# Degrees counted in the tiles' layout, small tables kept in SBUF, fewer transfers ahead of the stores of pass 1, half of the projection ahead of the gate

## The chip, the cores and the metric

One core of one Trainium2 chip. The metric is the time of one execution in device microseconds (us): for this kernel the time from the first to the last instruction of its one core and a little around it. "TensorE" is PE in the rows, "VectorE" DVE, "ScalarE" ACT, "GpSimd" POOL, "SyncE" SP; SPq and POOLq are the sequencers of the last two, which issue DMAs.

## What is computed

A graph layer on x (50000 nodes x 256, f32), with 25000 directed edges (src, dst, weight), dst sorted. Cut to what matters:

```
xn  = layernorm(x)
deg = segment_sum([ew, 1], [dst, self]);  dinv = rsqrt(deg)
gcn(h, W, b) = segment_sum((h @ W)[src] * dinv[src] * ew * dinv[dst], dst) + b     (with self loops)
t1  = 0.9 * gcn(xn, W1, b1) + 0.1 * xn
t2  = 0.9 * gcn(t1, W2, b2) + 0.1 * t1
mix = (q @ context) * sigmoid(gelu(layernorm(xn) @ Wg1 + bg1) @ Wg2 + bg2) @ Wproj + bproj
                 (context = softmax over all nodes of k, times v, per head; q, k, v from xn)
x   = x + t2 + mix
out = x + lns(layernorm(x))      (the log-domain linear layer: sign * exp(log(sum |x||w|)) + bias)
```

## The kernel before

The 50000 rows are cut into 98 tiles (TILES) of 512 rows: 128 partitions x 4 rows (ROWS), the last one overlapping its neighbour. Edges lie as 128 x 196 (EC), two columns a tile. Four passes go over all tiles, each a `Block` with one hand-written program per engine; the engines run freely, ordered by semaphores only (`after(engine, sem, value)` is a wait). `walk(engine, step)` calls `step` for every tile: the first four unrolled, a loop of 22 rounds of four, the rest unrolled. Inside `step`, `a.ahead(k)` is the tile k further on, so the order of the calls in `step` is the order of an engine's queue, and buffers are rings of 2 or 4 tiles (`a.b`, `a.u`).

- **Setup** (L180 on): the degrees of the nodes are counted as a product of one-hot matrices. VectorE splits each dst into a high and a low digit (base LO = 391, L330 to L345), makes two one-hot columns an edge chunk (L353, L354), TensorE sums 196 products of 128x391 (L459). deg becomes dinv (L379 to L388), a table 128 x 391 in node order, stored to DRAM as dinv_d (L285). The edge table info (src, dst, dst as float, weight; 8 numbers for a tile) goes to DRAM as info_d, and the weights are prepared (L396 to L417).
- **Pass 1**, names g_ (L519 to L747): layernorm statistics (VectorE), the roots by `pow` on GpSimd (L583), xn (ScalarE, L716), transposes (TensorE L197), high and low fp32r parts, products pPQ with the weights (TensorE L203, L701), g_qs (ScalarE L734) and g_h (VectorE L660, L662) scaled by the tile's degrees g_dv, stored as q_d and h1_d. GpSimd gathers dinv of the edges' dst (L597) and forms their coefficients g_c (L590). SyncE's queue per tile: load x (L524), load g_dv (L530), load g_info (L532, which waits for g_c of an older tile), store the roots st_d (L537) and r_d (L539), store q_d (L548) and h_d (L550).
- **Pass 2**, names k_ (L750 on): xn again from x and the roots loaded back (L783), keys, exponentials, the sums of the softmax context; messages of the edges: GpSimd gathers rows of q_d (L832), ScalarE and VectorE scale them, TensorE sums those of equal dst (pC), GpSimd scatters the sums into h1_d by two accumulating DMAs a tile (L844). SyncE loads x, roots, info, coefficients, rows of dst (L782 to L792) and stores xth, xtl and k_xb (L798 to L804).
- **Pass 3**, names m_ (L1084 on): from xth and xtl the hidden layer pH, scaled to hpre (VectorE L1253, by r_d broadcast as m_hscale), gelu (ScalarE L1406), hid_s as high part (L1409) and low part (L1258), the gate product pGt (TensorE L1358, L1359), tanh (ScalarE L1414), yT = gate times pO (VectorE L1264), its parts yTh (ScalarE L1418) and yTl (VectorE L1268), the projection pZ (TensorE L1340, L203) and the join with h1 and the squared degrees m_dd (GpSimd L1195, VectorE L1279). Gathers (L1175) and scatters (L1187) again, into agg_d.
- **Pass 4**, names f_ (L1427 on): the second layernorm and the log-domain layer. The change does not touch it.

The few lines that a sentence does not say, TensorE's and VectorE's order in pass 3:

```
edge_sums(a)                            # TensorE: pC
pe.wait_ge(hid_lo, a.t + 1)             # then the gate, then the projection of the tile before
...
scale_hidden(a)                         # VectorE: hpre
alike(a.ahead(1))                       # the edge masks m_same
rest_of_hidden(a)                       # hid_s, low part
rest_of_messages(a.ahead(1))
gated(a)                                # yT
join(a.ahead(-1), 0)
rest_of_gated(a)                        # yTl
```

Of the kernel before, what the change touches and what calls it, by code (L numbers as in the profile page):

```python
# [14 lines left out]
P, ROWS = 128, 4  # L15
# [13 lines left out]
LO = -(-NODES // P)  # L29
PAD = NODES  # L30
SPARE = LO * P
SCRATCH_ROWS = SPARE + 2 * P + P
HW = D + 8
# [66 lines left out]
def build_gps(nc, x, src, dst, edge_weight, W1, b1, W2, b2, Wqkv, Wproj, bproj, ln_g, ln_b,  # L100
# [7 lines left out]
    with ExitStack() as ctx:  # L108
# [25 lines left out]

        dinv_d = dram("dinv_d", (P * LO, 1))
        info_d = dram("info_d", (P, TILES, INFO))
        drow_d = dram("drow_d", (EC * P,))
        c1_d = dram("c1_d", (P, TILES, 2))
# [4 lines left out]
        st_d = dram("st_d", (TILES, P, 12))  # L143
# [18 lines left out]
        gsum, esum = sb("gsum", [P, 2, D]), sb("esum", [P, 2])  # L162

# [53 lines left out]
        with ExitStack() as s0:  # L217
# [14 lines left out]
            info = sb0("info", [P, TILES, INFO])  # L232
            dstT = ring0("dstT", 2, [P, P])
            hi, lo, fix, hi_i = sb0("hi", [P, EC]), sb0("lo", [P, EC]), sb0("fix", [P, EC]), sb0("hi_i", [P, EC], i32)
            iota_hi, iota_lo = sb0("iota_hi", [P, P]), sb0("iota_lo", [P, LO])
            UN = 4
            oneh, onel = ring0("oneh", UN, [P, P]), ring0("onel", UN, [P, LO])
            deg, dpos, dinv = sb0("deg", [P, LO]), sb0("dpos", [P, LO]), sb0("dinv", [P, LO])
            droot, dsq = sb0("droot", [P, LO]), sb0("dsq", [P, LO])
# [8 lines left out]
            info_r, dstT_p, dstT_r, kept = sem("info_r"), sem("dstT_p"), sem("dstT_r"), sem("kept")  # L248
# [5 lines left out]
            def _(sp):  # L254
# [24 lines left out]
                sp.wait_ge(info_r, 1)  # L279
                sp.dma_start(info_d.rearrange("p t f -> p (t f)"), info[:, :, :].rearrange("p t f -> p (t f)")).then_inc(kept, 16)  # L280
# [4 lines left out]
                sp.dma_start(dinv_d.rearrange("(p c) a -> p (c a)", c=LO), dinv[:, :]).then_inc(kept, 16)  # L285
                sp.wait_ge(kept, 16 * 6)

            @block.gpsimd
            def _(pool):
# [4 lines left out]
                pool.iota(iota_lo[:, :], [[1, LO]], base=0, channel_multiplier=0, allow_small_or_imprecise_dtypes=True).then_inc(setup_pool, 1)  # L294
# [30 lines left out]
            def _(dve):  # L325
# [3 lines left out]
                ch = Chain(dve, dve_steps, 19, 0)  # L329
# [3 lines left out]
                ch.link(v.tensor_scalar(hi_i[:, :], dstf[:, :], 1.0 / LO, -0.5, ALU.mult, ALU.add))  # L333
                ch.now()
                ch.link(v.tensor_copy(hi[:, :], hi_i[:, :]))
                ch.now()
                ch.link(v.scalar_tensor_tensor(lo[:, :], hi[:, :], -float(LO), dstf[:, :], ALU.mult, ALU.add))
                ch.now()
                v.tensor_scalar(fix[:, :], lo[:, :], float(LO) - 0.5, None, ALU.is_gt)
                ch.link(v.tensor_scalar(hi_i[:, :], lo[:, :], -0.5, None, ALU.is_lt))  # L340
                ch.now()
                ch.link(v.tensor_tensor(fix[:, :], fix[:, :], hi_i[:, :], ALU.subtract))
                ch.now()
                ch.link(v.tensor_tensor(hi[:, :], hi[:, :], fix[:, :], ALU.add))
                ch.link(v.scalar_tensor_tensor(lo[:, :], fix[:, :], -float(LO), lo[:, :], ALU.mult, ALU.add))  # L345
                ch.now()
# [19 lines left out]
                dve.wait_ge(src_in, 32)  # L366
                v.tensor_copy(info[:, :, 0:2].bitcast(i32), by_pair(src_i))
                v.tensor_copy(info[:, :, 2:4].bitcast(i32), by_pair(dst_i))
                v.tensor_copy(info[:, :, 4:6], by_pair(dstf))
                v.tensor_copy(info[:, :, 6:8], by_pair(ew_all)).then_inc(info_r, 1)  # L370

                dve.wait_ge(deg_sum, 1)
                ch.link(v.tensor_scalar(deg[:, :], pB[:, 0:LO], 1.0, None, ALU.add))
# [5 lines left out]
                ch.link(v.reciprocal(dinv[:, :], droot[:, :]))  # L379
# [1266 lines left out]
```

## Time and profile before

| | us |
|---|---|
| median of 3 runs | 3562.14 (3562.02 to 3564.8) |
| the profiled execution | 3564.51 |
| its span, first to last instruction | 3562.8 |
| granted TensorE clock, mean over the span | 0.982 of full speed |

| busy share of the span | PE | weight loads | DVE | ACT | POOL |
|---|---|---|---|---|---|
| | 91% | 76% | 77% | 60% | 54% |

| stage | us of the span |
|---|---|
| setup, up to the first product of pass 1 | 0 to 197 |
| pass 1 | 197 to 983 |
| pass 2 | 998 to 1858 |
| pass 3 | 1887 to 2913 |
| pass 4 | 2930 to 3562 |

The shares are averages over stages with different limits; a row of a stretch inside one stage says more. In a timeline row the first number is the start in us from the span's start, the second the duration, and the bracket at the end the idle time of the engine before it with what ended it. A wait row gives the idle time of an engine ahead of one line's instructions by what released it: total us, times, longest. Matmuls are pipelined, so their rows overlap.

### The profile page before, as it was taken

To read this page: it belongs to the slowest core of one execution; us is meant where nothing else is said; L and a number is where in the kernel's file an instruction comes from. 1 tells how busy PE (TensorE), PEld (TensorE's weight loads), DVE (VectorE), ACT (ScalarE), POOL (GpSimd) and SP (SyncE) were. 2 spreads that over 40 slices of the span, in tenths; PEclk is the share of its full clock that TensorE was granted. 3 is DMA by queue.
4 is the path that set the end of the run, shared out by engine and by line. 5 is a ranking of instruction groups with operands and counts; after the bars stand their busy time and mean duration, and the time that the engine had idled before them with its cause. 6 is when DMAs were issued, how large, how long until landed. Compare 5 with 4: busy or idle time off the path is not lost. (4 is left out here: it accounts for less than half of the span.)

```text
span 3562.8 us, 69895 instructions
## 1 busy us (share of the span) xinstructions
PE 3226.6 (91%) x17502; PEld 2718.1 (76%) x17502; DVE 2759.4 (77%) x7623; ACT 2132.1 (60%) x4024; POOL 1908.6 (54%) x1795
## 2 busy tenths in 40 slices
PE   8778888988979999999997999999999969999998
PEld 4467777777768888888886777777777757777777
DVE  8866666677668888888866777777777769999997
ACT  0055555555568888888863554545545447777776
POOL 0044444444446665666654555555555547777776
PEclk9889999999989999999998999999999989999999
DMA  1056666666589999999988999999999976777775
GB/s 43 8 163 198 199 198 198 198 205 201 191 276 321 319 316 316 318 322 318 317 247 278 294 294 291 295 294 294 294 292 296 293 221 226 248 248 248 248 248 183
DMA packets 467775, 887.02 MB, mean 249 GB/s; under 512 B 188661, under 2 KB 266422, under 8 KB 467726
## 3 DMA queue, kind: packets, MB, share of 16 engines
q1 hardware_dynamic: 386190, 781.92, 65.0%
q0 software_dynamic: 81536, 104.53, 14.7%
q8 instruction: 20, 0.33, 0.0%
q14 instruction: 29, 0.24, 0.0%
HBM read 470.27 MB, written 415.95 MB: 249 GB/s over the span
## 5 line engine op out<-in xcount | busy, mean ns | idle before, releaser
L1187 POOL DMA_INDIRECT agg_d<-m_comb,m_rowi x196 | 323.1, 1649 | 406.0 <-DMA agg_d<-m_comb,m_rowi 361.5
L844 POOL DMA_INDIRECT h_d<-k_comb,k_rowi x196 | 315.7, 1611 | 294.3 <-DMA h_d<-k_comb,k_rowi 160.9
L583 POOL TENSOR_TENSOR g_roots<-g_ve,minus_half 128x8 f32<-128x8 f32 x98 | 163.9, 1672 | 513.7 <-DVE g_ve L633 513.7
L1486 POOL TENSOR_TENSOR f_x2b<-f_x,ffnb_row 128x256 f32<-128x256 f32 x392 | 357.3, 940 | 134.8 <-issue 72.4
L1584 PE MATMUL f_pA<-wabsT,f_absx 128*128 128x256 f32 x1568 | 370.5, 379 | 0.0
L734 ACT ACTIVATE g_qs<-g_pPQ,g_dv 128x256 f32<-128x256 f32 x392 | 183.6, 468 | 303.7 <-DMA h_d<-g_h 246.2
L968 PE MATMUL k_pG<-k_xn,k_en 128*128 128x256 f32 x1568 | 354.8, 379 | 1.4 <-ACT k_en L1058 1.4
L1584 PEld LDWEIGHTS f_pA<-wabsT,f_absx 128*128 128x128 f32 x1568 | 297.6, 190 | 41.9
L203 PE MATMUL g_pPQ<-wpq_hi,g_xTh 128*128 128x512 f32 x784 | 320.3, 409 | 0.0
L968 PEld LDWEIGHTS k_pG<-k_xn,k_en 128*128 128x128 f32 x1568 | 290.3, 190 | 37.1 <-ACT k_en L1058 1.6
L203 PE MATMUL g_pPQ<-wpq_lo,g_xTh 128*128 128x512 f32 x784 | 312.7, 399 | 0.0
L203 PE MATMUL g_pPQ<-wpq_hi,g_xTl 128*128 128x512 f32 x784 | 311.2, 397 | 0.0
L662 DVE SCALAR_TENSOR_TENSOR g_h<-g_qs,g_dv,g_pPQ 128x256 f32<-128x256 f32 x392 | 188.2, 480 | 134.8 <-ACT g_qs L734 132.4
L716 ACT ACTIVATE g_xn<-g_xt,g_roots 128x256 f32<-128x256 f32 x392 | 232.7, 595 | 36.3 <-DVE g_r L646 36.3
L1264 DVE SCALAR_TENSOR_TENSOR m_yT<-m_gT,m_pO 128x1024 f32<-128x1024 f32 x98 | 119.7, 1221 | 171.4 <-issue 166.2
L1175 POOL DMA_INDIRECT m_xg<-h_d,m_info x196 | 204.9, 1045 | 76.3 <-issue 58.2
L832 POOL DMA_INDIRECT k_xg<-q_d,k_info x196 | 201.8, 1029 | 65.4 <-issue 59.7
L597 POOL DMA_INDIRECT g_dvd<-dinv_d,g_info x196 | 193.0, 984 | 62.5 <-issue 62.5
L203 PE MATMUL m_pZ<-wproj_hi,m_yTh 128*128 128x256 f32 x784 | 220.0, 281 | 0.0
L203 PE MATMUL m_pZ<-wproj_lo,m_yTh 128*128 128x256 f32 x784 | 219.7, 280 | 0.0
L203 PE MATMUL m_pZ<-wproj_hi,m_yTl 128*128 128x256 f32 x784 | 219.5, 280 | 0.0
L1015 ACT ACTIVATE k_xn<-k_xt,k_roots 128x256 f32<-128x256 f32 x392 | 212.6, 596 | 8.6 <-DMA k_roots<-st_d 8.6
(251 smaller groups left out, 9579.9 us busy)
## 6 DMA issues: line engine op xcount, KB each, us to landing
h_d<-g_h SPq DMA_DIRECT2D x98, 528.0 KB, 5.5
m_h<-h_d SPq DMA_DIRECT2D x98, 528.0 KB, 4.8
g_xt<-in_x SPq DMA_DIRECT2D x98, 512.0 KB
q_d<-g_qs SPq DMA_DIRECT2D x98, 512.0 KB, 4.4
k_xt<-in_x SPq DMA_DIRECT2D x98, 512.0 KB
xth_d<-k_xTh SPq DMA_DIRECT2D x98, 512.0 KB, 4.5
xtl_d<-k_xTl SPq DMA_DIRECT2D x98, 512.0 KB, 5.4
agg_d<-k_xb SPq DMA_DIRECT2D x98, 512.0 KB, 6.1
```

The source lines that it names most:

```text
L203: last = te.matmul(result, left(k, l), right(k, r), start=start and k == 0 and n == 0, stop=stop and k == 1 and n == len(PASSES) - 1)
L597: pool.indirect_dma_start(dvd[a.u][:, c:c + 1], None, dinv_d[:, :], where).then_inc(dvd_in, 16)
L662: v.scalar_tensor_tensor(h1[a.b][:, r, 0:D], qs[a.b][:, r, :], dv[a.u][:, r:r + 1], pPQ[:, r, 0:D], ALU.mult, ALU.add).then_inc(h_r, 1)
L716: done = a_.activation(xn[a.b][:, r, :], xt[a.u][:, r, :], ACT.Identity, bias=roots[a.u][:, 2 * ROWS + r:2 * ROWS + r + 1], scale=roots[a. ...
L832: pool.indirect_dma_start(xg[a.u][:, c, :], None, q_d[:, :], where).then_inc(g_in[a.u], 16)
L844: pool.indirect_dma_start(h1_d[:, :], where, comb[a.b][:, c, :], None, compute_op=ALU.add).then_inc(scattered, 16)
L968: last = te.matmul(pG[:, c, :], en[a.b][:, r, c * P:(c + 1) * P], xn[a.u][:, r, :], start=r == 0, stop=r == ROWS - 1)
L1015: last = a_.activation(xn[a.u][:, r, :], xt[a.u][:, r, :], ACT.Identity, bias=roots[a.u][:, 2 * ROWS + r:2 * ROWS + r + 1], scale=roots[a. ...
L1175: pool.indirect_dma_start(xg[a.u][:, c, :], None, h1_d[:, :], where).then_inc(g_in[a.u], 16)
L1187: pool.indirect_dma_start(agg2_d[:, :], where, comb[a.b][:, c, :], None, compute_op=ALU.add).then_inc(scattered, 16)
L1486: last = pool.tensor_tensor(x2b[a.b][:, r, :], x2[a.u][:, r, :], ffnb_row[:, :], ALU.add)
L1584: last = te.matmul(halves(pA)[:, r, :], absx[a.b][:, k, r * P:(r + 1) * P], wabsT[:, k, :], start=False, stop=r % 2 == 1 and k == 1)
```

## The change

- **Setup.** The degree table takes the tiles' layout: 392 columns (COLS = 98 x 4), number 4t + r of partition p being row r of tile t. The digits of a dst come from two rounds (base 4, then base 128) and two more operations; a table gidx holds the place of each dst in the new layout for the gathers. dinv lies in SBUF as dv_all, is stored to dinv_d for the gathers only, and two small loads bring the overlapping rows of the last tile back into it (L291, L292). dd_all is its square. info_all, dv_all, dd_all and st_all stay in SBUF for the kernel's whole run; info_d, c1_d and st_d are gone.
- **Pass 1.** SyncE loads x and stores q_d and h_d, nothing else. GpSimd copies g_dv (L594) and g_info (L601) out of the tables and the roots into st_all (L587), and writes the coefficients into info_all. r2 of all tiles stays in SBUF, is transposed at the end of the pass by TensorE, copied by ScalarE and stored once, in the order of the rows.
- **Pass 2.** The roots and info with the coefficients come by copies on GpSimd behind the gathers; SyncE loads x and the dst rows.
- **Pass 3.** The same for info and for m_dd (a copy of dd_all); hpre is one plain product without the reordering of rows; TensorE runs the projection of half a tile ahead of the gate and of the other half behind it, and VectorE joins the first half ahead of yT.

SyncE, its first tiles of pass 1, before (in a row: line, DMA, what is written, from what, shape):

```order
L524 DMA g_xt<-in_x 128x1024
L530 DMA g_dv<-dinv_d 128x4
L532 DMA g_info<-info_d 128x8
L537 DMA st_d<-g_roots 128x12
L539 DMA r_d<-g_r 128x4
L548 DMA q_d<-g_qs 128x1024
L550 DMA h_d<-g_h 128x1056
```

and with the change, from the end of the setup on:

```order
L287 DMA dinv_d<-dv_all 128x392
L291 DMA dv_all<-dinv_d 84x4
L292 DMA dv_all<-dinv_d 44x4
L218 UNCONDITIONAL_BRANCH
L541 UNCONDITIONAL_BRANCH
L546 DMA g_xt<-in_x 128x1024 x6
L555 DMA q_d<-g_qs 128x1024
L557 DMA h_d<-g_h 128x1056
```

The four small transfers between the load of x and the two stores are gone, and the setup has two loads more at its end.

GpSimd, one tile of pass 1, before and with the change:

```order
L583 TENSOR_TENSOR g_roots<-g_ve,minus_half 128x8
L590 TENSOR_TENSOR g_c<-g_info,g_dvd 128x2
L597 DMA g_dvd<-dinv_d,g_info 128x1 x2
```

```order
L582 TENSOR_TENSOR g_roots<-g_ve,minus_half 128x8
L609 TENSOR_TENSOR info_all<-g_info,g_dvd 128x2
L616 DMA g_dvd<-dinv_d,g_info 128x1 x2
L594 COPY g_dv<-dv_all 128x4
L601 COPY g_info<-info_all 128x8
L587 COPY st_all<-g_roots 128x12
```

Three copies stand behind the gathers of each tile.

TensorE around the gate product of one tile in pass 3, before (m_pC is the sum of the edges, m_pZ the projection of the tile before):

```order
L1329 MATMUL m_pC<-m_msg_hi,m_same 128x256
L1330 MATMUL m_pC<-m_msg_lo,m_same 128x256
L1358 MATMUL m_pGt<-m_hid_s,wg2s_hi 128x512
L1359 MATMUL m_pGt<-m_hid_s,wg2s_lo 128x512
...
L1340 MATMUL m_pZ<-c_parts,ones 128x512
L203 MATMUL m_pZ<-wproj_hi,m_yTh 128x256
```

and with the change:

```order
L1368 MATMUL m_pC<-m_msg_hi,m_same 128x256
L1369 MATMUL m_pC<-m_msg_lo,m_same 128x256
L1378 MATMUL m_pZ<-c_parts,ones 128x512
L204 MATMUL m_pZ<-wproj_hi,m_yTh 128x256
L204 MATMUL m_pZ<-wproj_lo,m_yTh 128x256
L204 MATMUL m_pZ<-wproj_hi,m_yTl 128x256
...
L1397 MATMUL m_pGt<-m_hid_s,wg2s_hi 128x512
L1398 MATMUL m_pGt<-m_hid_s,wg2s_lo 128x512
...
L1378 MATMUL m_pZ<-c_parts,ones 128x512
```

13 matmuls of the projection moved from behind the gate to ahead of it.

The diff, cut to its core:

```diff
@@ setup, SyncE
-                sp.wait_ge(info_r, 1)
-                sp.dma_start(info_d..., info...).then_inc(kept, 16)
...
-                sp.dma_start(dinv_d.rearrange("(p c) a -> p (c a)", c=LO), dinv[:, :]).then_inc(kept, 16)
+                sp.dma_start(dinv_d.rearrange("(p c) a -> p (c a)", c=COLS), dinv).then_inc(dinv_out, 16)
+                sp.wait_ge(dinv_out, 16)
+                by_row = dinv_d.rearrange("(p c) a -> p (c a)", c=COLS)
+                sp.dma_start(dv_all[REPEAT:P, TILES - 1, :], by_row[0:P - REPEAT, COLS - ROWS:COLS]).then_inc(tail_in, 16)
+                sp.dma_start(dv_all[0:REPEAT, TILES - 1, :], by_row[P - REPEAT:P, COLS - 2 * ROWS:COLS - ROWS]).then_inc(tail_in, 16)
+                sp.wait_ge(tail_in, 32)
@@ setup, VectorE (digits() is the eight operations of before, L333 to L345)
+                digits(quad, lo, dstf, ROWS, 0.375)
+                digits(tile_of, hi, quad, P, 0.4980)
+                ch.link(v.scalar_tensor_tensor(lo[:, :], tile_of[:, :], float(ROWS), lo[:, :], ALU.mult, ALU.add))
+                ch.link(v.scalar_tensor_tensor(quad[:, :], hi[:, :], float(COLS), lo[:, :], ALU.mult, ALU.add))
+                ch.link(v.tensor_copy(gidx[:, :], quad[:, :]))
...
+                dve.wait_ge(tail_in, 32)
+                v.tensor_tensor(dd_all[:, :, :], dv_all[:, :, :], dv_all[:, :, :], ALU.mult)
                 dve.wait_ge(setup_pe, 1)
@@ pass 1, SyncE
                 def step(a):
                     load_x(a.ahead(4))
-                    load_small(a.ahead(3))
-                    store_roots(a.ahead(1))
                     store(a.ahead(-1))
...
+                sp.wait_ge(r2T_r, 1)
+                sp.dma_start(r2_d[:, :], r2T[:, :]).then_inc(r2_out, 16)
                 store(At(24, 1))
-                sp.wait_ge(c1_r, TILES)
-                sp.dma_start(c1_d..., c1...).then_inc(c1_out, 16)
@@ pass 1, GpSimd
+                def keep_roots(a):
+                    pool.wait_ge(norm_r, a.t + 1)
+                    pool.tensor_copy(of_pair(st_all, a.t), roots[a.u][:, :]).then_inc(st_kept, 1)
+                def of_degrees(a):
+                    after(pool, h_r, ROWS * (a.t - 3))
+                    pool.tensor_copy(dv[a.u][:, :], of_pair(dv_all, a.t)).then_inc(dv_r, 1)
+                def of_edges(a):
+                    after(pool, c1_r, a.t - 3)
+                    pool.tensor_copy(info[a.u][:, :], of_pair(info_all, a.t)).then_inc(info_r, 1)
...
                     tile_roots(a.ahead(3))
                     coefs(a.ahead(-1))
                     gathers(a)
+                    of_degrees(a.ahead(1))
+                    of_edges(a.ahead(1))
+                    keep_roots(a)
@@ pass 1, TensorE, at the end
+                for r in range(ROWS):
+                    last = te.transpose(pT[0:TILES, 0, r * P:(r + 1) * P], r2[:, :, r], ident[:, :])
@@ pass 2, GpSimd (of_edges waits for row_r and mlo_r of tile t - 3, of_roots for xn_r)
                     scatters(a.ahead(-1))
                     gathers(a.ahead(3))
+                    of_roots(a.ahead(3))
+                    of_edges(a.ahead(4))
@@ pass 2, SyncE
                 def step(a):
                     load_tile(a.ahead(3))
-                    load_pair(a.ahead(4))
                     store(a)
@@ pass 3, GpSimd
                     scatters(a.ahead(-1))
                     gathers(a.ahead(3))
-                    squares(a)
+                    of_degrees(a)
+                    of_edges(a.ahead(4))
@@ pass 3, VectorE
-                    by_row = [w[:, :].rearrange("p (r n) -> p r n", r=ROWS) for w in (hpre, pH)]
-                    v.tensor_tensor(by_row[0], by_row[1], hscale[a.u][:, :].rearrange("p (n r) -> p r n", r=ROWS), ALU.mult).then_inc(hpre_r, 1)
+                    v.tensor_tensor(hpre[:, :], pH[:, :], hscale[a.u][:, :], ALU.mult).then_inc(hpre_r, 1)
...
                     rest_of_messages(a.ahead(1))
+                    join(a.ahead(-1), 0)
                     gated(a)
-                    join(a.ahead(-1), 0)
                     rest_of_gated(a)
@@ pass 3, TensorE
                     edge_sums(a)
+                    projection(a.ahead(-1), 0)
                     pe.wait_ge(hid_lo, a.t + 1)
...
-                    projection(a.ahead(-1))
+                    projection(a.ahead(-1), 1)
```

## Rows read from the trace of the kernel before

**Rows 1.** Windows of passes 1 to 3: each engine's busy us (x instructions), PEclk, DMA share, GB/s

```profile
300.00:950.00 650.00, 580.87 (x2917) 474.24 (x2916) 451.08 (x1621) 375.54 (x813) 308.85 (x324) 0.99 0.61 200
1100.00:1700.00 600.00, 600.00 (x3443) 531.16 (x3442) 490.98 (x1448) 485.64 (x1100) 361.49 (x275) 1.00 1.02 318
1900.00:2800.00 900.00, 816.47 (x4671) 704.00 (x4669) 688.53 (x1647) 451.21 (x696) 485.93 (x433) 1.00 1.00 295
```

**Rows 2.** Waits of the engines, 300 to 970 us: total us, times, longest

```profile
ACT g_qs L734 <- DMA h_d<-g_h: 214.4, 72, 4.7
```

**Rows 3.** Waits of SyncE's queue, 300 to 970 us

```profile
SPq L532 <- POOL g_c L590: 267.2, 82, 4.3
```

**Rows 4.** Timeline of one tile of pass 1: start, us, engine, line, instruction

```profile
306.41 0.19 POOL L590 TENSOR_TENSOR g_c<-g_info,g_dvd 128x2 f32 x1
...
306.77 0.33 SPq L532 DMA_DIRECT2D g_info<-info_d  x1
...
308.99 0.33 SPq L550 DMA_DIRECT2D h_d<-g_h  x1
...
314.64 0.47 ACT L734 ACTIVATE g_qs<-g_pPQ,g_dv 128x256 f32<-128x256 f32 x1 [2.38 <-DMA h_d<-g_h]
```

**Rows 5.** Timeline of TensorE over one tile of pass 1

```profile
310.00 1.09 PE L197 MATMUL g_pT<-ident,g_xn 128*128 128x128 f32 x8 [1.45 <-ACT g_xn L716]
...
315.36 0.28 PE L701 MATMUL g_pPQ<-s_parts,ones 128*128 128x256 f32 x1
315.48 0.39 PE L203 MATMUL g_pPQ<-wpq_hi,g_xTh 128*128 128x512 f32 x1
...
316.88 0.27 PE L701 MATMUL g_pPQ<-s_parts,ones 128*128 128x256 f32 x1
317.36 1.09 PE L197 MATMUL g_pT<-ident,g_xn 128*128 128x128 f32 x8 [0.21 <-ACT g_xn L716]
```

**Rows 6.** Timeline of VectorE in the setup: first digit operation, first one-hot operation

```profile
13.28 0.26 DVE L333 TENSOR_SCALAR i_hi_i<-i_dstf 128x196 int32<-128x196 f32 x1
...
15.80 0.29 DVE L353 TENSOR_SCALAR i_oneh<-i_iota_hi,i_hi 128x128 f32<-128x128 f32 x1
```

**Rows 7.** Waits of SyncE's queue, 150 to 300 us

```profile
SPq L217 <- DMA dinv_d<-i_dinv: 1.9, 1, 1.9
```

**Rows 8.** Timeline of GpSimd in pass 2: first scatters of two tiles in a row

```profile
1408.71 1.63 POOL L844 DMA_INDIRECT h_d<-k_comb,k_rowi  x1 [2.69 <-DVE k_rowi L888]
...
1417.32 1.63 POOL L844 DMA_INDIRECT h_d<-k_comb,k_rowi  x1 [2.48 <-DVE k_rowi L888]
```

**Rows 9.** Timeline of GpSimd at the start of pass 3

```profile
1882.38 1.01 POOL L1175 DMA_INDIRECT m_xg<-h_d,m_info  x1 [15.77 <-DMA m_drow<-drow_d]
```

**Rows 10.** Waits of the engines, 1900 to 2800 us

```profile
POOL agg_d L1187 <- DMA agg_d<-m_comb,m_rowi: 324.1, 84, 5.5
...
PE m_pGt L1358 <- DVE m_hid_s L1258: 82.7, 85, 1.8
```

**Rows 11.** Timeline of pass 3, from one gate product to the next

```profile
2406.67 0.50 PE L1358 MATMUL m_pGt<-m_hid_s,wg2s_hi 128*128 128x512 f32 x1 [0.91 <-DVE m_hid_s L1258]
...
2409.26 1.22 DVE L1264 SCALAR_TENSOR_TENSOR m_yT<-m_gT,m_pO 128x1024 f32<-128x1024 f32 x1 [1.74 <-issue]
...
2413.69 1.06 DVE L1253 TENSOR_TENSOR m_hpre<-m_pH,m_hscale 128x512 f32<-128x512 f32 x1
...
2416.29 0.69 DVE L1258 TENSOR_TENSOR m_hid_s<-m_hid,m_hid_s 64x512 fp32r<-64x512 f32 x1
...
2417.04 0.50 PE L1358 MATMUL m_pGt<-m_hid_s,wg2s_hi 128*128 128x512 f32 x1 [0.97 <-DVE m_hid_s L1258]
```

**Rows 12.** Instructions by line: count, ns min/median/max, first and last start, shapes

```profile
L1253 DVE TENSOR_TENSOR m_hpre<-m_pH,m_hscale x98: 1050/1066/1077, 1894.4 to 2899.9; 128x512 f32<-128x512 f32 x98
...
L906 DVE TENSOR_TENSOR k_xTl<-k_pT,k_xTh x196: 673/683/692, 995.9 to 1847.5; 128x512 fp32r<-128x512 f32 x196
...
L1195 POOL TENSOR_TENSOR m_dd<-m_dv x98: 195/209/949, 1900.3 to 2897.2; 128x4 f32<-128x4 f32 x98
```

More of the change, by code:

```diff
@@ L823, in _, with of_edges @@
             def _(pool):
+                def of_edges(a):
+                    if not a.live():
+                        return
+                    after(pool, row_r, a.t - 3)
+                    after(pool, mlo_r, a.t - 3)
+                    pool_waits_done(pool)
+                    pool.tensor_copy(info[a.u][:, :], of_pair(info_all, a.t)).then_inc(info_r, 1)
                 def gathers(a):
@@ L832, in gathers, with of_roots @@
                         pool.indirect_dma_start(xg[a.u][:, c, :], None, q_d[:, :], where).then_inc(g_in[a.u], 16)
+                def of_roots(a):
+                    if not a.live():
+                        return
+                    after(pool, xn_r, a.t - 3)
+                    pool_waits_done(pool)
+                    pool.tensor_copy(roots[a.u][:, :], of_pair(st_all, a.t)).then_inc(roots_r, 1)
                 def scatters(a):
@@ L848, in step @@
                     gathers(a.ahead(3))
+                    of_roots(a.ahead(3))
+                    of_edges(a.ahead(4))
+                for u in range(3):
+                    of_roots(At(0, u))
+                for u in range(4):
+                    of_edges(At(0, u))
                 for b in range(2):
@@ L913, in rest_of_messages @@
                     for c in range(2):
-                        last = v.scalar_tensor_tensor(msg_lo[a.b][:, c, :], xg[a.u][:, c, :], c1[a.u][:, c:c + 1],
+                        last = v.scalar_tensor_tensor(msg_lo[a.b][:, c, :], xg[a.u][:, c, :], info[a.u][:, 6 + c:7 + c],
                                                       msg_hi[a.b][:, c, :].bitcast(f32), ALU.mult, ALU.subtract)
@@ L1166, in _, with of_edges @@
             def _(pool):
+                def of_edges(a):
+                    if not a.live():
+                        return
+                    after(pool, row_r, a.t - 3)
+                    after(pool, mlo_r, a.t - 3)
+                    pool_waits_done(pool)
+                    pool.tensor_copy(info[a.u][:, :], of_pair(info_all, a.t)).then_inc(info_r, 1)
                 def gathers(a):
@@ L1199, in step @@
                     gathers(a.ahead(3))
-                    squares(a)
+                    of_degrees(a)
+                    of_edges(a.ahead(4))
+                for u in range(4):
+                    of_edges(At(0, u))
                 for u in range(3):
@@ L1331, in edge_sums, with projection @@
                     last.then_inc(comb_p, 1)
-                def projection(a):
+                def projection(a, half):
                     if not a.live():
@@ L1382, in _ @@
                 walk(pe, step)
[L1383 removed]
+                projection(At(24, 1), 0)
+                projection(At(24, 1), 1)
             @block.scalar
```

235 lines of the change are left out of this document (105 added, 130 removed).

## The prediction

> **What bounds the kernel now.** I read the views from the whole to the single tile: the busy time of the engines in a stretch from the middle of each of the passes 1, 2 and 3, then the waits in that stretch, then the timeline of one or two tiles in it. The profiled execution took 3564.5 us (span 3562.8); the median of the runs is 3562.1, so what I sum against the first is lowered by 2.4 at the end. A measurement of this kernel tells about 0.2% (7 us) from no change.
>
> [rows 1] show three different limits. In pass 1 TensorE is busy 580.9 of 650 us, in pass 2 600.0 of 600, in pass 3 816.5 of 900, with the clock at 0.99 to 1.00 in all three. A tile is 36, 50 and 54 TensorE instructions in these passes, so the counts give 8.02 us a tile in pass 1 (81 tiles) and 8.71 in pass 2; the tile shown in [rows 11] takes 10.37 in pass 3. Pass 2 is TensorE's alone: there only fewer or shorter matmuls would help, and the change touches none.
>
> Pass 1 is not TensorE's. [rows 2]: ScalarE stood still 214.4 us ahead of g_qs (72 times) for the landing of the store h_d of an earlier tile, whose buffer g_qs or the tile beside it must reuse. Why the store is late stands in [rows 3]: SyncE's queue waited 267.2 us in 82 times, 3.3 us a tile, at L532 for g_c of GpSimd. L532 is the load of g_info, a load for a tile three ahead, and q_d and h_d are queued behind it. [rows 4] show one such tile in order: g_c starts at 306.41, then the info load issues at 306.77, two small stores follow, h_d only issues at 308.99, and the next tile's g_qs starts at 314.64 after 2.38 us of waiting for that store. So the load that holds the queue is ended by GpSimd, GpSimd by this tile's statistics, and those by the transposes that ScalarE is late for: a loop through four engines.
>
> What TensorE needs for a tile is read from [rows 5]: transposes at 310.00, the last product of that tile at 316.88; the rows at 315.36 and 315.48 show that such a one holds TensorE for 0.12 us, so the tile is 7.00 us of work, and the next transposes came at 317.36, 7.36 after the first.
>
> Pass 3 is a loop of latencies. [rows 11] go from one gate product m_pGt to the next: m_pGt at 2406.67; yT (after the tanh on ScalarE) 2.59 later; then yTh on ScalarE, yTl, a coefficient and a join on VectorE, and hpre at 2413.69, 4.43 after yT; the low part of hid_s 2.60 later, after gelu and its rounding on ScalarE and the edge masks on VectorE; m_pGt at 2417.04, 0.75 later. That is 10.37 in all, VectorE or ScalarE at work in all of it but the hand-overs. TensorE waits for hid_s at m_pGt, 82.7 us in 85 times [rows 10], 0.97 us a tile, and the projection m_pZ lies nowhere in that loop.
>
> **The change part by part.**
>
> *Pass 1, store queue.* SyncE loses the loads of g_dv and g_info and the stores of st_d and r_d, four issues of about 0.35 us a tile and the wait on GpSimd. q_d and h_d then issue when they are written. The store of the tile in [rows 4] would have issued about 2 us or more earlier, against the 2.38 that g_qs waited. What ends next is TensorE's 7.00: 98 x (8.02 - 7.00) = 100 us. Bounds: the 7.00 is the floor of the same matmuls; at the other end the tile stays at 7.36 as in [rows 5], where the wait for the store was short, and the gain is 65. I take 100, since a tile that ran at 7.36 still had TensorE waiting at its end for ScalarE, behind a late g_qs.
>
> *Pass 1, GpSimd.* Three copies a tile take the place of the DMAs. The nearest row is the small product m_dd of pass 3, 0.21 us [rows 12]; three are 0.6 us a tile, behind the coefficients and the gathers. GpSimd's work was 308.9 us for 81 tiles, 3.8 a tile [rows 1]; 4.4 of 7.0 still fit, and g_dv is copied for a later tile. Cover: GpSimd's idle time. If that failed, g_qs would wait for g_dv by at most these 0.6 us, 59 us in all; this lies within the second rival.
>
> *Setup.* A second round of digits: the first, eight operations, takes from 13.28 to 15.80 [rows 6], 2.5 us or 0.32 each; two more operations and a copy of the same shape add 1.0. Then the tail: dinv_d must land (1.9 us, [rows 7]), two tiny loads must follow, and a product of two tables waits for them ahead of the weights' copies, on VectorE and on the path to pass 1. I take 4 us (bounds 2 and 6, one to three landings of that length). Together +7.5, from 5 to 10. The 196 one-hot products keep their shape, 392 columns for 391.
>
> *Pass 2.* Copies of roots and of info (0.4 us a tile, [rows 12]) on GpSimd. They go behind the gathers, where GpSimd idles 2.5 us ahead of the next scatter [rows 8]. The info copy waits for msg_lo of the next tile, as SyncE's load did; behind it on GpSimd stands only this tile's scatter. TensorE is the bound, so the shorter SyncE queue brings nothing: 0. If the cover failed, a scatter would be 0.4 later, which ScalarE's buffers take up for a time only; the bound is 98 x 0.4 = 39 us, and I hold it unlikely with 2.5 us of idle.
>
> *Ends of the passes.* The last transposes of r and one store: +1 at the end of pass 1. Pass 2 starts with fewer loads: -0.5. In pass 3 the first gathers waited 15.8 us for the edge rows [rows 9] behind small loads on the queue; they now need only a copy from SBUF, but the matrix chain in front of the first tile is nearly as long: -3.
>
> *Pass 3, hpre.* With r kept in row order, hpre reads and writes in one run. [rows 12]: it takes 1066 ns strided, and the contiguous operation on the same 128x512 with one operand in PSUM takes 683. It lies on the loop: 0.38 a tile, 98 x 0.38 = 37 us. Bounds 0 and 37; I take 37.
>
> *Pass 3, projection.* Half of m_pZ goes ahead of m_pGt, into the 0.97 us that TensorE waits, and the join ahead of yT, into time that VectorE is idle. TensorE finishes earlier what nobody on the loop waits for. I take 0. TensorE's own floor is 10.37 - 0.97 = 9.40, under the 9.99 that the loop then has.
>
> A rule weighed against this: the row of m_dd [rows 12] has a median of 209 and a maximum of 949 ns, so GpSimd at times waits for something in a small operation. The Trainium skill, "SBUF — State Buffer", section "SBUF: two separate sides", says that VectorE and GpSimd share a pair of ports as an exclusive lock, held for a whole instruction; so each new copy could hold VectorE up, too. By the trace I take 0 for it, since the long one of a pair is VectorE's, which blocks GpSimd; by the rule at its worst, one copy of 0.2 us a tile on VectorE's loop in pass 3, the sum would be 20 us higher.
>
> **Sum:** -100 + 7.5 + 0 + 1 - 0.5 - 3 - 37 = -132; 3564.5 - 132 = 3432.5, and against the median **3430 us** (3.7% less).
>
> **The rivals.**
>
> *B, pass 1 stops at 7.36.* For it: that period is the one seen with the store hardly late; GpSimd's copies come on top. Against it: TensorE's work is 7.00 there. The gain falls by 98 x 0.36 = 35: 3465.
>
> *C, pass 3 falls to TensorE.* If moving the projection shortened the loop too, TensorE's 9.40 would be the tile: 98 x 0.59 = 58 more, 3372. Against it: no step of the loop waits for m_pZ.
>
> *D, pass 3 does not move.* The DMA queues are busy 1.00 of the time there [rows 1], and GpSimd waits 3.9 us a tile for the landing of its scatters [rows 10]; if these set the pace, hpre's 0.38 turns into waiting and 37 us are lost: 3467. Against it: pass 2 had 1.02 and 318 GB/s where pass 3 has 295, and the change takes small loads off. At 1.02 the tile would be 10.17, half the gain.
>
> *E, slower: the scatters of pass 2.* One scatter to the next takes 8.61 us there, as long as TensorE's tile [rows 8]. The stores of xth and xtl move ahead, past a wait on SyncE, and may now fall on the scatter's landing. If the chain became as long as in pass 3 (10.37), pass 2 would lose 98 x 1.66 = 163 us and the kernel end at 3593, 0.9% slower. It decides from 1.35 us a tile on, a chain of 10.06. For it: DMA at 1.02. Against it: GpSimd idles 2.5 us in each chain, and the bytes only fall. The Trainium skill, "DMA: Bandwidth & Descriptors", section "Queues, rings and completion order", says that a DMA engine takes turns between queues packet by packet; by that a burst of stores stretches a scatter rather than stopping it. No run here shows that yet.
>
> *F, the change does not do what it says:* the projection half is such a part in my sum already (0); this is within the chance of the forecast.
>
> **How the numbers follow.** Forecast .59; B .16; D .12; B and D together .03 (3502); C .04; E .04; .02 for a part of E that cancels the gain. The range leaves out C, E and B with D: its low end is the forecast less 25 (setup at 5 gives 2.5, the starts of the passes 5, and 0.18 us a tile of what C would give another 17), 3405; its high end takes in B or D (3467) with setup at 10 and 10 us of copies that show, 3480. Faster by over 0.2%: all but E and the last, .94; same .02; slower .04.
>
> **What would show it.** Pass 1: SyncE no longer waits on GpSimd, g_qs not for h_d, and TensorE's share is near 1.00 at 7.0 us a tile; wrong if it stands at 7.3 or more. Pass 2: 8.7 a tile, TensorE at 600 of 600. Pass 3: hpre at 0.68, a tile near 10.0, TensorE still waiting for hid_s, some 0.6; wrong if the tile is 10.3 or 9.4. Setup: the first product of pass 1 some 7 us later. The forecast is wrong as a whole if pass 1 gives less than 60 us.

## The result, and the profile after

The changed kernel takes 3416.03 us (median of 4 runs, 3413.61 to 3416.13) against 3562.08 before: ratio 0.9587, 95% interval 0.9571 to 0.9604. That is 146 us less; 132 were forecast, and the range of 3405 to 3480 holds it. The span went from 3562.8 to 3414.3. By stages, cut in each trace at the first and last product g_pPQ of pass 1, the first transpose and last matmul of pass 2, and the first m_pH and last matmul of pass 3 (so pass 2 is taken from 994.1 to 1864.1 before, a little wider than the stretch given ahead):

| stage | before, us | after, us | difference | forecast |
|---|---|---|---|---|
| setup | 196.5 | 202.5 | +6.0 | +7.5 |
| pass 1 | 786.3 | 683.1 | -103.2 | -100 |
| to pass 2 | 11.3 | 15.0 | +3.7 | +0.5 |
| pass 2 | 870.0 | 865.2 | -4.8 | 0 |
| to pass 3 | 23.2 | 19.6 | -3.6 | -3 |
| pass 3 | 1025.7 | 979.3 | -46.4 | -37 |
| to the end | 649.8 | 649.5 | -0.3 | 0 |

The windows of the three passes in the changed kernel, to be held against [rows 1]:

```profile
300.00:850.00 550.00, 548.88 (x2844) 461.20 (x2843) 421.91 (x1580) 380.60 (x790) 338.65 (x552) 1.00 0.65 228
1100.00:1700.00 600.00, 600.00 (x3440) 531.33 (x3439) 488.85 (x1443) 485.10 (x1102) 417.39 (x414) 1.00 1.03 316
1850.00:2700.00 850.00, 805.03 (x4625) 695.17 (x4624) 641.98 (x1623) 436.74 (x685) 520.52 (x513) 1.00 1.00 307
```

A tile of pass 1 is still 36 matmuls, so 2844 of them in 550 us are 6.96 us a tile, with TensorE busy 548.9: it is the bound now. Pass 2 is unchanged at 8.72. In pass 3, 4625 in 850 us are 9.92 a tile.

The waits of pass 1 after, of the engines (300 to 850 us) and then of SyncE's queue:

```profile
ACT g_qs L763 <- PE g_pPQ L725: 111.2, 211, 2.0
...
ACT g_qs L763 <- POOL g_dv L594: 55.1, 32, 2.6
```

```profile
SPq L555 <- ACT g_qs L763: 394.4, 79, 5.5
```

The wait of [rows 2], g_qs for the landing of h_d, is gone: g_qs waits for its product, and at times for GpSimd's copy g_dv, which did not exist before. SyncE no longer waits for GpSimd [rows 3], but for ScalarE to fill the next rows to store.

Pass 3 from one gate product to the next, the counterpart of [rows 11]; the row of hpre, as in [rows 12]; and waits of pass 3, as in [rows 10]:

```profile
2307.59 0.50 PE L1397 MATMUL m_pGt<-m_hid_s,wg2s_hi 128*128 128x512 f32 x1 [0.53 <-DVE m_hid_s L1297]
...
2310.18 1.22 DVE L1303 SCALAR_TENSOR_TENSOR m_yT<-m_gT,m_pO 128x1024 f32<-128x1024 f32 x1 [0.95 <-issue]
...
2314.61 0.69 DVE L1292 TENSOR_TENSOR m_hpre<-m_pH,m_hscale 128x512 f32<-128x512 f32 x1
...
2316.77 0.69 DVE L1297 TENSOR_TENSOR m_hid_s<-m_hid,m_hid_s 64x512 fp32r<-64x512 f32 x1
...
2317.52 0.50 PE L1397 MATMUL m_pGt<-m_hid_s,wg2s_hi 128*128 128x512 f32 x1 [0.53 <-DVE m_hid_s L1297]
```

```profile
L1292 DVE TENSOR_TENSOR m_hpre<-m_pH,m_hscale x98: 678/684/691, 1787.6 to 2750.7; 128x512 f32<-128x512 f32 x98
```

```profile
POOL agg_d L1224 <- ACT m_comb L1441: 108.5, 33, 4.2
...
PE m_pGt L1397 <- DVE m_hid_s L1297: 45.0, 86, 0.7
POOL agg_d L1224 <- DMA agg_d<-m_comb,m_rowi: 39.0, 15, 4.8
```

The loop is 9.93 us. Gate to yT (2.59) and yT to hpre (4.43) are what they were; hpre to the low part of hid_s fell from 2.60 to 2.16, and hpre itself from 1066 to 684 ns. TensorE still waits for hid_s, 0.52 us a tile. The scatters' wait for their own landing, 324.1 us in a window of 900 before, is 39.0 in one of 850.

### The profile page after: what moved, and what is told of

It is laid out like the page before. It is cut to its first block and busy times, and to the rows that moved or that the text cites. A ratio compares the mean times of both kernels' runs of the same rounds, so it can differ in the third digit from the quotient of the medians.

```text
span 3414.3 us, 68947 instructions
## 1 busy us (share of the span) xinstructions
PE 3203.7 (94%) x17506; PEld 2717.1 (80%) x17506; DVE 2698.1 (79%) x7635; ACT 2144.2 (63%) x4025; POOL 2075.2 (61%) x2383
## 5 line engine op out<-in xcount | busy, mean ns | idle before, releaser
L1224 POOL DMA_INDIRECT agg_d<-m_comb,m_rowi x196 | 330.9, 1688 | 324.7 <-ACT m_comb L1441 118.4
L877 POOL DMA_INDIRECT h_d<-k_comb,k_rowi x196 | 339.6, 1733 | 220.6 <-ACT k_comb L1105 177.9
L858 POOL DMA_INDIRECT k_xg<-q_d,k_info x196 | 217.9, 1112 | 59.6 <-issue 59.3
L1641 ACT ACTIVATE f_xf<-f_x,f_nmr,f_rstd 128x256 f32<-128x256 f32 x392 | 203.2, 600 | 22.5 <-DVE f_nmr L1571 22.5
```

The lines of the kernel that those rows point to most:

```text
L858: pool.indirect_dma_start(xg[a.u][:, c, :], None, q_d[:, :], where).then_inc(g_in[a.u], 16)
L877: pool.indirect_dma_start(h1_d[:, :], where, comb[a.b][:, c, :], None, compute_op=ALU.add).then_inc(scattered, 16)
L1224: pool.indirect_dma_start(agg2_d[:, :], where, comb[a.b][:, c, :], None, compute_op=ALU.add).then_inc(scattered, 16)
L1641: last = a_.activation(xf[a.b][:, r, :], x2[a.u][:, r, :], ACT.Identity, bias=nmr[a.u][:, r:r + 1], scale=rstd[a.u][:, r:r + 1])
```

## The experiments

Tiles of a pass are given by the spacing of g_qs or of hpre over the tiles 10 to 90, as mean; pass 1 of the changed kernel is 6.99 by that, pass 3 9.92, and before 8.03 and 10.36. The ratios in brackets are against the kernel before, measured again beside each group of runs (medians 3551.0 to 3558.2 us). Pass 1 takes 682.2 to 683.6 us in the change and the five runs that leave it untouched, which tells how much a difference there can mean.

### What held pass 1: the wait, the transfers, or both

**Stores first in the queue of the kernel before.**

```diff
                     load_x(a.ahead(4))
-                    load_small(a.ahead(3))
-                    store_roots(a.ahead(1))
                     store(a.ahead(-1))
+                    store_roots(a.ahead(1))
+                    load_small(a.ahead(3))
```

> The kernel before with one edit: in pass 1 SyncE's queue has the stores of q_d and h_d ahead of the small stores and the small loads; all transfers and everything else stay. Queue theory (the stores were late because they stood behind the load that waits for GpSimd's g_c): pass 1 falls from 786 us to near 690 (7.0 to 7.1 us a tile), the rest stays, 3562 becomes about 3465. Traffic theory (pass 1 gained because four small transfers a tile are gone): the transfers are all there, so pass 1 stays near 786 and the time near 3562.

Measured: 3636.55 us (ratio 1.023, 1.0212 to 1.0248), pass 1 849 us, 8.93 a tile. Neither theory had this. Waits of pass 1 in this run, and its timeline over one round:

```profile
POOL g_c L590 <- DMA g_dvd<-dinv_d,g_info: 249.6, 62, 5.0
...
ACT g_qs L734 <- DMA h_d<-g_h: 147.7, 55, 3.5
```

```profile
504.30 0.20 POOL L590 TENSOR_TENSOR g_c<-g_info,g_dvd 128x2 f32 x1 [3.87 <-DMA g_dvd<-dinv_d,g_info]
...
506.43 0.36 SPq L550 DMA_DIRECT2D h_d<-g_h  x1
506.47 0.95 POOL L597 DMA_INDIRECT g_dvd<-dinv_d,g_info  x1 [0.30 <-issue]
...
508.27 1.11 SPq L539 DMA_DIRECT2D r_d<-g_r  x1
...
513.53 0.19 POOL L590 TENSOR_TENSOR g_c<-g_info,g_dvd 128x2 f32 x1 [4.42 <-DMA g_dvd<-dinv_d,g_info]
```

Turning the order round leaves each store behind the wait for g_c of the round before; and now the small stores stand behind the large ones, where r_d takes 1.11 us to issue instead of 0.36. GpSimd's g_c waits 4.0 us a tile for its gather, which leaves at the same moment as q_d and h_d (506.4) and lands 7 us later: one coefficient to the next is 9.2 us. The edit shows that the order alone is no cure; it does not tell the two theories apart.

**The wait alone, put into the changed kernel.**

```diff
                     load_x(a.ahead(4))
+                    after(sp, h_r, ROWS * a.t)
+                    after(sp, c1_r, a.t)
                     store(a.ahead(-1))
```

> The changed kernel with one edit: in pass 1 SyncE waits for the same two counts as before (g_h of an older tile, g_c of GpSimd) ahead of the stores, with no transfer added. Queue theory: the wait alone brings most of the loss back, pass 1 at 7.6 to 8.0 us a tile instead of 6.97, so 60 to 100 us, 3476 to 3516. Traffic theory: no bytes are added, pass 1 stays at 683 us and the time at 3416.

Measured: 3424.06 us (0.9629, 0.9613 to 0.9645), pass 1 691.8, 7.03 a tile: 9 us, where 60 to 100 were expected. The queue did wait, as the waits of SyncE's queue from 300 to 850 us show:

```profile
SPq L554 <- POOL info_all L611: 290.2, 57, 5.8
```

The theory that the wait by itself made the loss falls here. The engines' waits and the window of the same stretch show why it costs so little:

```profile
ACT g_qs L765 <- DMA h_d<-g_h: 89.8, 54, 2.4
```

```profile
300.00:850.00 550.00, 546.63 (x2818) 457.75 (x2817) 422.33 (x1565) 370.13 (x784) 338.18 (x547) 1.00 0.64 226
```

ScalarE waits for the landing of h_d again, 1.7 us in 54 of some 78 tiles, but TensorE is still busy 546.6 of 550 us: the late store is hidden behind TensorE's work.

**The four small transfers alone**, with dummy data, behind the stores, then ahead of them:

```diff
                     load_x(a.ahead(4))
+                    small_transfers(a)        # dv 128x4, info 128x8, st 128x12, r 512x1; ahead
                     store(a.ahead(-1))
+                    small_transfers(a)        # or here, behind
```

> The changed kernel with four small transfers a tile put back into pass 1, behind the stores and with nothing that waits for them: a load of 128x4, one of 128x8, a store of 128x12 and one of 512 single numbers, of dummy data; the result is unchanged. Queue theory: they lie in idle time of the queues (the DMA share of pass 1 was 0.65), pass 1 stays within 10 us of 683. Traffic theory: 60 to 100 us come back, 3476 to 3516.

> The changed kernel with the four dummy transfers ahead of the stores in pass 1 and no wait for g_c. Sum theory: the loop through GpSimd is not closed, so the stores are late by four issues only, 2 us, and pass 1 stays at 7.0 to 7.3 us a tile, plus 0 to 30 us, 3416 to 3446. Traffic theory (small transfers ahead of the stores delay their landing, whatever they wait for): most of the loss returns, plus 60 to 100, 3476 to 3516.

Measured: behind, 3440.50 us (0.9657, 0.9629 to 0.9685), pass 1 709.5; ahead, 3429.48 (0.9638, 0.9622 to 0.9654), pass 1 695.1. So 26 and 12 us (the four runs of the first spread from 3424.0 to 3443.9, and the profile is of the longest). The median tile stays at 6.93 in both; behind the stores 18 of 97 tiles are over 8 us, against 2 in the changed kernel. Neither is the loss of 103.

**The wait and the transfers together**, as the queue was before; and the same with each transfer cut to one row of 4 to 12 numbers:

```diff
                     load_x(a.ahead(4))
+                    after(sp, h_r, ROWS * a.t)
+                    sp.dma_start(dv_x...)     # then, behind this load:
+                    after(sp, c1_r, a.t)
+                    sp.dma_start(info_x...); sp.dma_start(st_x...); sp.dma_start(r_x...)
                     store(a.ahead(-1))
```

> The changed kernel with SyncE's whole queue of pass 1 as it was before: a dummy load of 128x4, the wait for GpSimd's g_c, a dummy load of 128x8, two dummy stores (128x12, and 512 single numbers), then q_d and h_d; the result is unchanged. The wait alone brought 9 us back and the transfers alone (behind the stores) 26. Sum theory (the wait, the issue times and the landing of the store add up to one loop, which decides only when it is longer than TensorE's 6.97): pass 1 returns to 7.7 to 8.1 us a tile, plus 75 to 105 us, about 3490 to 3520. Separate theory (the two costs are independent and the rest of the gain of pass 1 came from elsewhere, the copies in SBUF above all): plus 35, 3450.

> As the run with the whole queue (wait for g_c and four dummy transfers ahead of the stores), but each of the four moves one row of 4 to 12 numbers, so that the issue times stay and the small packets go. If the issue times on SyncE close the loop: as with the whole queue, plus 75 to 105 us. If it is the packets (1000 small ones a tile ahead of the store in the DMA queues): near the wait alone, plus 9 to 30 us, 3425 to 3446.

Measured: with the transfers 3537.29 us (0.9934, 0.9917 to 0.9950), pass 1 800.2; with the tiny ones 3502.35 (0.9839, 0.9822 to 0.9855), pass 1 767.4. All of the gain of pass 1 is given back (117 us of 103), although wait and transfers alone cost 9 and 12. So the copies in SBUF, which this run keeps, are not what gained, and the separate theory falls. Timeline of a tile with the whole queue:

```profile
502.91 0.20 POOL L626 TENSOR_TENSOR info_all<-g_info,g_dvd 128x2 f32 x1 [0.35 <-DMA g_dvd<-dinv_d,g_info]
...
505.46 0.33 SPq L559 DMA_DIRECT2D h_d<-g_h  x1
...
511.58 0.47 ACT L780 ACTIVATE g_qs<-g_pPQ,g_dv 128x256 f32<-128x256 f32 x1 [4.04 <-DMA h_d<-g_h]
```

h_d issues 2.55 us after g_c (2.58 in [rows 4], 0.99 on average with the wait alone), lands later, and g_qs waits 4.04 us for it. The median landing of h_d in pass 1, from the DMA issues of the three runs (wait alone, wait and transfers, wait and tiny transfers):

```profile
h_d<-g_h SPq DMA_DIRECT2D x78, 528.0 KB, 4.0
```

```profile
h_d<-g_h SPq DMA_DIRECT2D x68, 528.0 KB, 5.5
```

```profile
h_d<-g_h SPq DMA_DIRECT2D x70, 528.0 KB, 4.2
```

The traces show how the loop closes, and that it spans two tiles: h_d has two buffers, so a store holds up the rows of the tile after the next. In the kernel before, from the store of [rows 4], issued at 308.99, to the one two tiles on:

```profile
314.56 0.17 DVE L660 COPY g_h<-g_dv 128x4 f32<-128x4 f32 x1 [0.27 <-DMA h_d<-g_h]
...
318.10 1.40 DVE L624 BATCH_NORM_STATS2 g_stat<-g_xt 128x6 f32<-128x256 f32 x4
...
320.71 1.67 POOL L583 TENSOR_TENSOR g_roots<-g_ve,minus_half 128x8 f32<-128x8 f32 x1 [3.04 <-DVE g_ve L633]
...
322.39 0.20 POOL L590 TENSOR_TENSOR g_c<-g_info,g_dvd 128x2 f32 x1
...
324.88 0.33 SPq L550 DMA_DIRECT2D h_d<-g_h  x1
```

The store lands, VectorE fills the four rows of g_h, only then takes the statistics of a later tile, GpSimd makes their roots and then g_c, and g_c lets the next store out. The legs as means over the tiles 15 to 85, in us; "idle" is what the landed buffer waits for VectorE and g_c, behind the roots, for its gather:

| run | landing | landing to g_c | g_c to h_d | together | idle in it |
|---|---|---|---|---|---|
| before | 5.4 | 8.1 | 2.6 | 16.1 | 0.1 |
| wait alone | 3.9 | 9.2 | 1.0 | 14.1 | 1.3 |
| wait and transfers | 5.5 | 8.5 | 2.4 | 16.4 | 0.4 |
| wait and tiny transfers | 4.1 | 9.8 | 1.8 | 15.7 | 1.8 |

TensorE's work for two tiles is 13.9. Before, and with the whole queue, the loop is longer and almost without idle time: two tiles are 16.1 and 16.4, as measured (8.03 and 8.18 each). With the wait alone the loop without its idle time is 12.8, and TensorE hides it; without the wait there is no loop. The tiny transfers are another case: the loop without idle time is 13.9 there, no longer than TensorE's work, and g_c stands for its gather:

```profile
POOL info_all L626 <- DMA g_dvd<-dinv_d,g_info: 124.3, 69, 2.5
```

From g_c to the issue of the second gather is 2.2 us, its landing 5.4 and the next g_c 0.3 later, together the 7.87 of the tile: the loop on GpSimd that the run with the stores first had at 8.9, and that takes 7.03 with the wait alone. The issues were shorter, too (0.25 us instead of 0.33 to 0.38). So this run does not tell how the 117 us divide into issue times and packets; why the gather lands later in it was not tested.

### Pass 3

**hpre strided again**, with r stored in the old order:

```diff
-                    v.tensor_tensor(hpre[:, :], pH[:, :], hscale[a.u][:, :], ALU.mult)
+                    v.tensor_tensor(by_row[0], by_row[1], hscale[a.u][:, :].rearrange("p (n r) -> p r n", r=ROWS), ALU.mult)
```

> The changed kernel with r stored in the old order and hpre reading it strided again, everything else as changed. Loop theory (hpre lies on the loop through ScalarE and VectorE that sets pass 3): hpre takes 1.07 us instead of 0.68, a tile of pass 3 goes from 9.92 to 10.30, plus 37 us, 3453. TensorE theory (pass 3 gained because half of the projection fills the wait ahead of the gate): TensorE still waited 0.5 us a tile, so hpre's 0.38 changes that by less than a third, plus 0 to 12 us, 3416 to 3428.

Measured: 3449.78 us (0.9706, 0.9687 to 0.9725), pass 3 1016.2 instead of 979.3, 10.31 a tile: 36.9 us, as the loop has it (98 x 0.38 = 37).

**The projection whole behind the gate again:**

```diff
                     edge_sums(a)
-                    projection(a.ahead(-1), 0)
                     pe.wait_ge(hid_lo, a.t + 1)
...
+                    projection(a.ahead(-1), 0)
                     projection(a.ahead(-1), 1)
...
-                    join(a.ahead(-1), 0)
                     gated(a)
+                    join(a.ahead(-1), 0)
                     rest_of_gated(a)
```

> The changed kernel with the whole projection behind the gate again and the first join behind yT, as before; all else as changed. Loop theory: no step of the loop waits for the projection, pass 3 stays at 9.92 us a tile, 0 to 3 us, 3416 to 3419. TensorE theory: TensorE loses the work that filled its wait, 0.3 to 0.5 us a tile, plus 30 to 50, 3446 to 3466.

Measured: 3415.83 us (0.9598, 0.9582 to 0.9614), pass 3 980.1, 9.93 a tile. Moving half of the projection is worth nothing in this kernel.

**More copies on GpSimd:**

```diff
+                    for k in range(2):
+                        pool.tensor_copy(of_pair(more[k], a.t), of_pair(dv_all, a.t))
                     pool.tensor_copy(dv[a.u][:, :], of_pair(dv_all, a.t)).then_inc(dv_r, 1)
```

(the same ahead of the roots of pass 2 and of m_dd in pass 3).

> The changed kernel with two more copies of 128x4 a tile on GpSimd, into a spare table, ahead of g_dv in pass 1, of the roots in pass 2 and of m_dd in pass 3: 0.4 us a tile more on GpSimd in each. Cover theory: they lie in GpSimd's idle time and VectorE is not held up, 0 to 5 us in all, 3416 to 3421. Port rule at its worst (a copy holds VectorE up for as long as it takes, on the loop of pass 3): 0.2 to 0.4 us a tile of pass 3, plus 20 to 40, 3436 to 3456. Edge of the cover in pass 1 (ScalarE already waits for g_dv there, 55 us in 79 tiles, without TensorE waiting): if its slack is used up, plus 20 to 40 in pass 1 instead.

Measured: 3416.70 us (0.9617, 0.9603 to 0.9631), pass 1 682.8, pass 3 979.9. The cover holds, with 0.4 us a tile to spare, and VectorE's loop is not held up by copies there.

**The next step of the loop moved**, then the same with a semaphore of its own for the rows of dst in pass 2, then the first with the projection whole behind the gate:

```diff
                     coefs(a.ahead(1))
-                    join(a.ahead(-2), 1)
                     scale_hidden(a)
...
                     gated(a)
+                    join(a.ahead(-1), 1)
                     rest_of_gated(a)
```

> The changed kernel with one more step of the loop of pass 3 moved: the second join (0.8 us on VectorE between yTl and hpre) goes into the 1.2 us in which VectorE waits for yTh, of the tile just projected, which half 1 of the projection behind the gate has finished by then. Loop theory: the loop falls to 9.1 us, under TensorE's work, and TensorE is the bound at 9.3 to 9.4: minus 50 to 60 us, 3356 to 3366. If something else holds pass 3 at 9.9 (DMA at a share of 1.00, the scatters): 0 to minus 10, 3406 to 3416.

> As the run with the join moved, and the rows of dst in pass 2 load under a semaphore of their own, so that xn of the first tile waits for x alone. The first xn of pass 2 started 5.8 us after its load with the change and 3.6 before: minus 2 us against the run with the join alone, all of it at the start of pass 2; 0 if x itself lands as late.

> As the run with the join moved, with the whole projection behind the gate. Then half 1 is ready about 4.4 us after the gate's start instead of 2.7, so the second join ends at 5.4 and pushes yTl by 0.4: the loop is 9.5, over TensorE's 9.35: plus 10 to 20 us against the run with the join alone. If the split of the projection is worth nothing here either: 0.

Measured: the first two do not settle; six runs of each lie between 3361.4 and 3429.1, and between 3357.2 and 3428.3 (medians 3404.9 and 3399.9), so that nothing is told of the 2 us of the semaphore in the total. The profiles show the 2 us: from the last product of pass 1 to the first matmul of pass 2 it is 11.9 us against 14.1. Pass 3 by windows of 400 us, first of a run of the first kernel that took 3361.4, then of one of the second that took 3393.5, and a wait of the latter's second window:

```profile
1850.00:2250.00 400.00, 399.98 (x2310) 347.34 (x2310) 322.08 (x816) 212.93 (x342) 264.80 (x257) 1.00 1.04 324
2250.00:2650.00 400.00, 399.93 (x2314) 347.50 (x2313) 320.93 (x814) 213.71 (x343) 265.23 (x258) 1.00 1.04 325
```

```profile
1850.00:2250.00 400.00, 399.81 (x2312) 347.35 (x2312) 322.11 (x814) 212.97 (x343) 264.63 (x258) 1.00 1.04 324
2250.00:2650.00 400.00, 380.79 (x2166) 323.98 (x2165) 302.98 (x764) 199.35 (x319) 256.30 (x240) 1.00 1.00 305
```

```profile
ACT m_comb L1440 <- DMA agg_d<-m_comb,m_rowi: 68.3, 31, 3.5
```

In the fast one TensorE is busy for the whole 400 us and a tile is 9.35: what bounds is TensorE, and the DMA queues stand at 1.04 and 324 GB/s. In the other the second window falls to 380.8, and there ScalarE waits 68.3 us for the landing of scatters before it may write m_comb. So the scatters, which rival D took for the bound at 10.4, do bound pass 3 from about 9.4 us a tile on, some of the time. What tips a run was not found.

The third is steady: 3385.91 us (3384.82 to 3387.16; 0.9533, 0.9520 to 0.9546), pass 3 951.7, 9.65 a tile. It is 30 us faster than the change, and the best kernel here that holds its time. Against the first one's best run it costs 28 us of pass 3 where 10 to 20 were expected: with the join moved, the split of the projection is worth something, but the kernel with it is then at the limit of its scatters.

## Why the prediction was right, and where its steps were not

- **Pass 1, size right, reason half right.** The floor of 7.00 by TensorE's matmuls was met (6.96), and rival B, a stop at 7.36, did not come. But the step "why the store is late stands in" the wait for g_c was wrong as the sole cause: the wait alone brings 9 us, the four transfers alone 12 to 26, both 117. The loop was misread as well. The statistics ahead of g_c do not wait for late transposes; on VectorE they stand behind g_h, which waits for the landing of h_d itself, and the loop takes two tiles. The wait is the link that closes it; the landing (5.4 of 16.1 us) and the way from g_c to the issue (2.6) make it longer than TensorE's work. A sum that had taken out the wait and left the transfers would have come out nearly right too (pass 1 at 695.1), and for a reason that the forecast did not have.
- **Copies on GpSimd at nothing: right.** Two more a tile cost nothing either. In pass 1 ScalarE does wait for g_dv, 55.1 us in all, but TensorE does not wait for ScalarE.
- **Setup, 7.5, was 6.0.** The digits took from 13.08 to 19.10, 6.0 us instead of the 2.5 of [rows 6], as summed; the timeline of VectorE in the setup of the changed kernel, first digit operation and first one-hot operation:

```profile
13.08 0.26 DVE L343 TENSOR_SCALAR i_hi_i<-i_dstf 128x196 int32<-128x196 f32 x1
...
19.10 0.28 DVE L372 TENSOR_SCALAR i_oneh<-i_iota_hi,i_hi 128x128 f32<-128x128 f32 x1
```

The tail was over-sized: 4 were taken, 2.1 it was, the low end of the bounds. The loads had been issued while VectorE still had work; it waited 1.54 us and then took 0.57 for the product; the remaining 0.4 of the 6.0 was not traced (timeline, the second tail load and that product):

```profile
163.29 0.35 SPq L292 DMA_DIRECT2D dv_all<-dinv_d  x1
164.84 0.57 DVE L431 TENSOR_TENSOR dd_all<-dv_all 128x392 f32<-128x392 f32 x1 [1.54 <-DMA dv_all<-dinv_d]
```

- **To pass 2, forecast +0.5, was +3.7.** The step missed is a wait that the change added: x and the rows of dst count on one semaphore, so xn of the first tile waits for both. The timeline at the start of pass 2, changed kernel:

```profile
892.72 0.34 SPq L813 DMA_DIRECT2D k_xt<-in_x  x1
...
893.11 0.43 SPq L816 DMA_DIRECT2D k_drow<-drow_d  x1
...
898.56 2.07 ACT L1056 ACTIVATE k_xn<-k_xt,k_roots 128x256 f32<-128x256 f32 x4 [11.82 <-DMA k_drow<-drow_d]
```

The load of x issues at 892.72, and xn starts at 898.56, on the landing of the rows of dst; before it was 3.6 us. With a semaphore of its own the stretch is 2.2 us shorter, as the experiment shows. The other 1.5 lies ahead of that load, which issues 7.1 us after the last product of pass 1 and 5.5 before: there stand the last transposes and the store of r, taken at 1.
- **Pass 2, 0, was -4.8.** The tile is 8.72 in both, TensorE 600.0 of 600. The gain lies in the first two tiles. As the timelines read, ScalarE had to wait for the first gathered rows k_xg ahead of the second xn, and the gathers for loads in the queue; no run tests this alone. The first messages in the timelines, before and with the change:

```profile
1001.85 0.91 ACT L1036 ACTIVATE k_msg_hi<-k_xg,k_c 128x256 fp32r<-128x256 f32 x2 [5.12 <-DMA k_xg<-q_d,k_info]
```

```profile
903.19 0.90 ACT L1077 ACTIVATE k_msg_hi<-k_xg,k_info 128x256 fp32r<-128x256 f32 x2
```

Now info comes from SBUF, the first gather starts 2.2 us after the load of x (6.8 before), and the wait is gone. The forecast had counted loads only for the start of the pass. Rival E did not come.
- **Pass 3, 37, was 46.4.** hpre gave its 37 (36.9 by the experiment), the projection its 0. The term that was missing: with hpre strided the changed kernel still needs 10.31 a tile and not 10.36, which is 5 us, and is 9.5 us shorter over the pass. The last section has one place of that; the rest was not traced. That the total came within 14 us of the forecast is in part luck: the start of pass 2 was 3.2 us worse and pass 2 itself 4.8 better than forecast.
- **Rival D** was set aside for the right sign and not for the right reason: DMA at 1.00 did not hold the tile at 10.4, but the scatters are the next limit, 0.5 us a tile away.
- **Rival C** came true in the run with the join moved, by another edit: TensorE bounds pass 3 at 9.35 once the join leaves the loop, in the executions that the scatters do not hold up.

## What to carry to other kernels

A wait in a queue is not yet a price: a loop through several engines costs only what it is longer than the bound, so two parts of it can cost 9 and 12 alone and 117 together, and removing either is nearly the whole gain. Follow the loop from the consumer that stands still back to itself, landing and issue times included and over as many tiles as its buffers span, and hold it against the bound's work for as many tiles, before naming one of its steps. And work that is moved into an engine's idle time is worth nothing until it leaves the chain that makes the engine idle.

## What was not expected of the hardware

In pass 3 before, the small cast of m_rowi on VectorE, which lies on the loop, takes 170 ns as a rule and up to 435 (its line in the kernel before; min, median, max):

```profile
L1237 DVE CAST m_rowi<-m_rowf x98: 168/170/435, 1892.6 to 2892.1; 128x2 int32<-128x2 f32 x98
```

It is over 250 ns in 25 of 98 tiles, and in the longest it starts some 0.6 us after a scatter began on GpSimd, as in this timeline of the kernel before:

```profile
2384.18 1.57 POOL L1187 DMA_INDIRECT agg_d<-m_comb,m_rowi  x1 [0.30 <-issue]
...
2384.79 0.43 DVE L1237 CAST m_rowi<-m_rowf 128x2 int32<-128x2 f32 x1
```

Of the tiles 10 to 90 the 17 that take over 10.43 us have a mean of 346 ns there, the 41 under 10.32 one of 169. With the change the scatters come at another time, and 3 of 98 are long; the same line in the changed kernel:

```profile
L1277 DVE CAST m_rowi<-m_rowf x98: 169/170/371, 1786.7 to 2742.8; 128x2 int32<-128x2 f32 x98
```

With the strided hpre in the changed kernel there is none over 170, which goes with its 10.31 instead of 10.36 a tile. Other casts that met a scatter 0.5 or 1.0 to 1.3 us after its start took 170, so the moment counts, and which moment was not varied by an experiment. The Trainium skill, "SBUF — State Buffer", section "Who interferes with whom", says that a cast may use both of VectorE's port pairs and then contends with GpSimd for the shared one. The trace agrees as far as these rows go; the forecast had looked for this lock in the copies, where the run with more of them shows nothing.
